# Biases of a gated recurrence as operands of tanh, the weight split shared among engines, and large loads placed between weight chunks

### What does this kernel compute?

```
# layer 0: a gated recurrence over 128 steps (batch 32, width 128)
z = sigmoid(concat(x_t, h) @ Wz + bz)
r = sigmoid(concat(x_t, h) @ Wr + br)
h_cand = tanh(concat(x_t, r * h) @ Wh + bh)
h_new = (1 - z) * h + z * h_cand            # the output of the step
h = tanh(h_new @ Wp + bp) if (t + 1) % 4 == 0 and t < 127 else h_new
# then x = x + shared GEGLU expert + the two best of 12 GEGLU experts (4096 tokens)
# layer 1: h = tanh(x_t @ Wx + h @ Wh + b) over 128 steps, then
#          layernorm, quantized linear, gelu, layernorm, quantized linear, x = x + result
```

### Which lines change?

- The gates' biases and Wp's are loaded as a 128x4 tile gate_b by element-wise DMAs from ScalarE's queue, and given to tanh as its bias; the gate biases of z and r are halved by VectorE first. The products with bias rows x_bias and prop_bias go.
- ScalarE forms the high halves of the weights and the scaled input weights gx by Copy; before, VectorE and GpSimd did. VectorE forms the low halves of w_first first, the rest inside step 0. A tanh on a tile of zeros stands ahead of ScalarE's work.
- GpSimd splits the other biases; the three small loads for them are issued by SyncE and no longer by ScalarE. TensorE waits for the bias moves after group 0 and no longer ahead of it.
- x and the residual are loaded in parts, and from the third part of x on, each later load is issued behind a weight chunk.

```diff
@@ SyncE
-            sp.dma_start(wp_sb[:, :], gru_wp).then_inc(gru_in, 16)
-            sp.dma_start(h_prev[:, :], h0_t).then_inc(h0_in, 16)
+            sp.dma_start(wp_sb[:, :], gru_wp).then_inc(wp_in, 16)
+            sp.dma_start(bias_in[KEPT_ROWS:KEPT_ROWS + 1, :], b2).then_inc(bias_loaded, 16)
+            sp.dma_start(bias_in[KEPT_ROWS + 1:KEPT_ROWS + 2, :], rnn_b.rearrange("k a -> a k")).then_inc(bias_loaded, 16)
+            sp.dma_start(bias_in[KEPT_ROWS + 2:ROWS, :], gru_bp.rearrange("k a -> a k")).then_inc(bias_loaded, 16)
...
             load_weights(0)
             load_weights(1)
-            sp.dma_start(xt_sb[:, first:TOKENS], x_t[:, first:TOKENS]).then_inc(gru_x, 16)
-            sp.dma_start(res[:, :, :], x_tok.rearrange("q (i n) -> q i n", i=QUADS)).then_inc(res_in, 16)
...
+            second = 12 * P
+            sp.dma_start(res[:, 0:QUAD, :], x_tok[:, 0:QUAD * D].rearrange("q (i n) -> q i n", i=QUAD)).then_inc(res_in, 16)
+            sp.dma_start(xt_sb[:, first:second], x_t[:, first:second]).then_inc(gru_x, 16)
+
+            later = [(xt_sb[:, second:TOKENS], x_t[:, second:TOKENS], gru_x2),
...
             for c in range(2, QUADS):
                 sp.wait_ge(w1_lo, c - 1)
                 load_weights(c)
+                if c - 2 < len(later):
+                    dst, src, landed = later[c - 2]
+                    sp.dma_start(dst, src).then_inc(landed, 16)
@@ GpSimd
-            pool.wait_ge(gru_in, 16 * 3)
-            pool.tensor_scalar(gx[:, :, :], g_w[:, 0, :, :], W_SCALE, None, ALU.mult).then_inc(w_scaled, 1)
+
+            pool.wait_ge(bias_loaded, 64)
+            pool.tensor_copy(bias_p[:, 0, :], bias_in[:, :]).then_inc(bias_split, 1)
...
+            pool.tensor_copy(bias_p[:, 2, :], bias_r[:, 1, :]).then_inc(bias_split, 1)
@@ TensorE
-            pe.wait_ge(consts, 12)
-            pe.wait_ge(gru_in, 16 * 3)
-            pe.wait_ge(w_scaled, 1)
-            pe.wait_ge(w_split, 8)
-            pe.wait_ge(bias_moved, 96)
+            pe.wait_ge(consts, 8)
+            pe.wait_ge(gru_in, 16 * 2)
+            pe.wait_ge(gx_ready, 1)
...
-                        x_part(q + 1, o, 2)
-                        prop_bias(o)
+                        x_product(q + 1, o, 2)
...
             gru_quad(0, 0)
+            pe.wait_ge(bias_moved, 96)
+            gru_quad(0, 1)
             pe.wait_ge(gru_x, 16)
-            gru_quad(0, 1)
@@ ScalarE
+            act.dma_start(h_prev[:, :], h0_t).then_inc(first_in, 16)
+            row = FIRST_ROWS + BG_AT // P
+            for g in range(3):
+                act.dma_start(gate_b[:, g:g + 1], bias[row + g:row + g + 1, :].rearrange("r n -> n r")).then_inc(gate_b_in, 16)
+            act.dma_start(gate_b[:, 3:4], gru_bp).then_inc(gate_b_in, 16)
+
+            act.wait_ge(ln_init, 3)
+            act.activation(g_r[:, 0:4], dq[:, :], ACT.Tanh)
+            act.wait_ge(gru_in, 16 * 2)
+            act.activation(w_first[:, 0, :, :], g_w[:, 1, 0:2, :], ACT.Copy, scale=W_SCALE).then_inc(w_high, 1)
+            act.activation(gx[:, :, :], g_w[:, 0, :, :], ACT.Copy, scale=W_SCALE).then_inc(gx_ready, 1)
+            act.activation(w_prod[:, 0, :], g_w[:, 1, 2, :], ACT.Copy, scale=0.25 * W_SCALE).then_inc(w_high, 1)
+            act.activation(w_new[:, 0, 0:3, :], g_w[:, 1, :, :], ACT.Copy, scale=0.5 * W_SCALE).then_inc(w_high, 1)
+            act.wait_ge(wp_in, 16)
+            act.activation(w_new[:, 0, 3, :], wp_sb[:, :], ACT.Copy, scale=0.5 * W_SCALE).then_inc(w_high, 1)
+            act.wait_ge(gate_b_ready, 1)
...
-                    act.activation(g_r[:, :], r_ps[p][:, z_cols(s)], ACT.Tanh, scale=0.5 / W_SCALE).then_inc(r_tanhed, 1)
+                    act.activation(g_r[:, :], r_ps[p][:, z_cols(s)], ACT.Tanh, scale=0.5 / W_SCALE,
+                                   bias=gate_b[:, 1:2]).then_inc(r_tanhed, 1)
@@ VectorE
+            def low_halves():
+                dve.wait_ge(w_high, 2)
+                dve.scalar_tensor_tensor(w_prod[:, 1, :], g_w[:, 1, 2, :], 0.25 * W_SCALE, w_prod[:, 0, :], ALU.mult,
                                          ALU.subtract).then_inc(w_split, 1)
...
+                        if not side:
+                            low_halves()
```

More of the change, by code:

```diff
@@ L111, in build @@
         scale_row = sb("scale_row", [P, P], BF16)
+        gate_b = sb("gate_b", [P, 4])
         wp_sb = sb("wp_sb", [P, P])
@@ L290, in build @@
         w_split = sem("w_split")
+        w_high = sem("w_high")
+        gx_ready = sem("gx_ready")
+        first_in = sem("first_in")
+        gate_b_in = sem("gate_b_in")
+        gate_b_ready = sem("gate_b_ready")
+        wp_in = sem("wp_in")
+        gru_x2 = sem("gru_x2")
+        res_in2 = sem("res_in2")
         hp_ready = sem("hp_ready")
@@ L449, in _ @@
             load_weights(1)
-            sp.dma_start(xt_sb[:, first:TOKENS], x_t[:, first:TOKENS]).then_inc(gru_x, 16)
-            sp.dma_start(res[:, :, :], x_tok.rearrange("q (i n) -> q i n", i=QUADS)).then_inc(res_in, 16)
[L452 to L458, removed]
+            second = 12 * P
+            sp.dma_start(res[:, 0:QUAD, :], x_tok[:, 0:QUAD * D].rearrange("q (i n) -> q i n", i=QUAD)).then_inc(res_in, 16)
+            sp.dma_start(xt_sb[:, first:second], x_t[:, first:second]).then_inc(gru_x, 16)
+            later = [(xt_sb[:, second:TOKENS], x_t[:, second:TOKENS], gru_x2),
+                     (res[:, QUAD:QUADS, :], x_tok[:, QUAD * D:QUADS * D].rearrange("q (i n) -> q i n", i=QUADS - QUAD), res_in2),
+                     (we2_sb[:, :], we2, exp_in),
+                     (be1_sb[:, :], bias[0:FIRST_ROWS, :].rearrange("(e c) n -> e (c n)", c=E_ROWS), exp_in)]
+            later += [(dst[:, :], src, l1_in) for dst, src in ((wx_sb, rnn_wx), (rwh_sb, rnn_wh), (w1_raw, w1_t), (w2_raw, w2_t))]
+            later += [(dst[:, :], src.to_broadcast([P, src.shape[1]]), l1_in)
+                      for dst, src in ((ln1w_sb, ln1_w), (ln1b_sb, ln1_b), (b1_sb, b1), (ln2w_sb, ln2_w), (ln2b_sb, ln2_b))]
+            later += [(b2_col[:, :], b2.rearrange("a n -> n a"), l1_in)]
             for c in range(2, QUADS):
@@ L539, in _ @@
             pool.memset(bias_words[:, ROWS * P // 4:ROWS * P // 2], 0.0).then_inc(bias_zeroed, 1)
-            pool.wait_ge(gru_in, 16 * 3)
-            pool.tensor_scalar(gx[:, :, :], g_w[:, 0, :, :], W_SCALE, None, ALU.mult).then_inc(w_scaled, 1)
+            pool.wait_ge(bias_loaded, 64)
+            pool.tensor_copy(bias_p[:, 0, :], bias_in[:, :]).then_inc(bias_split, 1)
+            pool.wait_ge(bias_split, 1)
+            pool.tensor_tensor(bias_r[:, 0, :], bias_in[:, :], bias_p[:, 0, :], ALU.subtract).then_inc(bias_chain, 1)
+            pool.wait_ge(bias_chain, 1)
+            pool.tensor_copy(bias_p[:, 1, :], bias_r[:, 0, :]).then_inc(bias_split, 1)
+            pool.wait_ge(bias_split, 2)
+            pool.tensor_tensor(bias_r[:, 1, :], bias_r[:, 0, :], bias_p[:, 1, :], ALU.subtract).then_inc(bias_chain, 1)
+            pool.wait_ge(bias_chain, 2)
+            pool.tensor_copy(bias_p[:, 2, :], bias_r[:, 1, :]).then_inc(bias_split, 1)
             pool.iota(iota_e[:, :], [[1, E]], base=0, channel_multiplier=0,
@@ L671, in x_product @@
                           start=(g != 2), stop=False, skip_group_check=True)
[L673 to L679, removed]
             def add(dst, w, v):
@@ L687, in add_high @@
                 add(dst, w[:, 1, g, :], v[:, 0, :])
-            def prop_bias(p):
-                add(zc_ps[p][:, prop_cols], bias3[:, BP_AT:BP_AT + P], scale_row[:, 0:BATCH])
             def shared_up(p, part):
@@ L714, in gru_quad @@
                         pe.wait_ge(hp_hi, q + 1)
+                        if not side:
+                            x_product(0, 0, 1)
+                            pe.wait_ge(w_split, 1)
                         add_high(r_at, w_first, 1, h_prev_p)
-                        add_high(z_at, w_first, 0, h_prev_p)
+                        if side:
+                            add_high(z_at, w_first, 0, h_prev_p)
                         pe.wait_ge(hp_ready, 2 * q + 1)
                         add(r_at, w_first[:, 0, 1, :], h_prev_p[:, 1, :]).then_inc(r_gate, 1)
+                        if not side:
+                            x_product(0, 0, 0)
+                            x_product(0, 0, 2)
+                            add_high(z_at, w_first, 0, h_prev_p)
                         add(z_at, w_first[:, 0, 0, :], h_prev_p[:, 1, :]).then_inc(z_gate, 1)
+                        if not side:
+                            pe.wait_ge(w_split, 5)
                     else:
@@ L743, in gru_quad @@
                     if s == 3 and valid(q + 1):
-                        x_part(q + 1, o, 1)
+                        x_product(q + 1, o, 1)
                     elif side:
@@ L764, in gru_quad @@
                     if s == 3 and valid(q + 1):
-                        x_part(q + 1, o, 0)
+                        x_product(q + 1, o, 0)
                     if s == QUAD - 1 and last:
@@ L791, in turn_h @@
```

(61 more changed lines are left out.)

### Where does the old version spend its time?

How to read it: one execution, slowest core, us unless ns; L and a number is a source line. 1 busy time by engine, 2 the same in 40 slices (tenths; PEclk the granted TensorE clock), 3 DMA queues, 4 the chain that set the end, 5 groups by cost and what they waited for, 6 DMA issues and landing times.

```text
span 697.1 us, 19987 instructions
## 1 busy us (share of the span) xinstructions
PE 594.4 (85%) x5417; PEld 466.0 (67%) x5418; DVE 491.0 (70%) x2327; ACT 308.9 (44%) x1197; POOL 259.8 (37%) x590
## 2 busy tenths in 40 slices
PE   1899999999999999995899999999757889888853
PEld 1666666666666666664789898988646678677632
DVE  3678888888888887887755555555312789898886
ACT  0333333333333333331434344443212688888874
POOL 3045555544455544456000000000056666674221
PEclk9999999999999999997899999999955565767755
DMA  5911111001111110103222121212121111211001
GB/s 152 390 34 32 32 32 32 28 20 32 32 32 32 32 28 20 32 32 115 61 71 76 61 75 60 75 61 74 39 57 53 40 47 54 60 56 49 24 16 30
DMA packets 33908, 39.75 MB, mean 57 GB/s; under 512 B 6706, under 2 KB 30410, under 8 KB 33494
## 3 DMA queue, kind: packets, MB, share of 16 engines
q1 hardware_dynamic: 28912, 30.21, 13.6%
q0 software_dynamic: 4096, 8.40, 4.2%
q10 hardware_dynamic: 870, 0.79, 0.3%
HBM read 23.62 MB, written 13.63 MB: 53 GB/s over the span
## 4 chain that ended last, share of the span: by engine, by line
PE 54%; DVE 17%; issue 10%; ACT 6%; POOL 6%; DMA 3%; SPq 1%; DVEq 1%; ACTq 0%; POOLq 0%
PE bank L682 27%; PE bank L903 12%; POOL we_sb L615 3%; PE bank L694 3%; PE bank L971 2%; PE bank L670 2%; DVE s_act L1333 2%; ACT g_c L1042 2%; DVE g_e_p L1287 2%; DMA we_sb<-slots_out,slot 2%; DVE g_rh_p L1270 2%; PE bank L874 1%; DVE xt_sb L1605 1%; PE bank L938 1%; PE bank L949 1%
## 5 line engine op out<-in xcount | busy, mean ns | idle before, releaser
L615 POOL DMA_INDIRECT we_sb<-slots_out,slot x64 | 66.5, 1040 | 200.4 <-DMA slots_out<-e_y 175.6
L682 PE MATMUL bank<-bias,ones_b 128*128 128x256 bf16 (+1 forms) x434 | 104.8, 249 | 0.0
L1480 DVE SCALAR_TENSOR_TENSOR e_act<-bank,be_col,e_gl 128x256 f32<-128x256 f32 x129 | 54.5, 477 | 54.6 <-ACT e_gl L1103 50.0
L903 PE MATMUL bank<-xg_t,we_sb 128*128 128x256 f16 x774 | 92.8, 275 | 0.0
L903 PEld LDWEIGHTS bank<-xg_t,we_sb 128*128 x774 | 76.4, 99 | 9.0
L971 PEld LDWEIGHTS bank<-r_t,rwh_sb 128*128 128x128 f32 x254 | 62.3, 288 | 28.3 <-ACT r_t L1183 22.8
L597 POOL DMA_INDIRECT slots_in<-h_tok,sent x64 | 73.9, 1155 | 17.4 <-issue 16.9
L971 PE MATMUL bank<-r_t,rwh_sb 128*128 128x32 f32 x254 | 64.5, 344 | 11.7 <-ACT r_t L1183 10.9
L1042 ACT ACTIVATE g_c<-bank 128x32 f32<-128x32 f32 x128 | 25.2, 197 | 101.3 <-PE bank L682 101.3
L565 POOL TENSOR_SCALAR hot_q<-iota_e,tix 128x12 f32<-128x12 f32 x64 | 20.7, 329 | 128.1 <-DVE tix L1326 128.1
L682 PEld LDWEIGHTS bank<-g_rh_p,w_prod 128*128 128x128 f16 x384 | 27.9, 98 | 58.4 <-DVE g_rh_p L1270 24.5
(11 more groups left out here) (214 smaller groups left out, 1448.2 us busy)
## 6 DMA issues: line engine op xcount, KB each, us to landing
xg<-slots_in SPq DMA_DIRECT2D x43, 128.0 KB, 2.1
slots_out<-e_y SPq DMA_DIRECT2D x43, 128.0 KB, 1.9
e_gl<-in_we SPq DMA_DIRECT2D x32, 144.0 KB, 2.2
we_sb<-in_we SPq DMA_DIRECT2D x1, 2304.0 KB
res<-in_x_tok SPq DMA_DIRECT2D x1, 2048.0 KB, 11.9
res<-x SPq DMA_DIRECT2D x16, 128.0 KB
out<-o_sb SPq DMA_DIRECT2D x32, 64.0 KB, 1.7
xt_sb<-in_x_t SPq DMA_DIRECT2D x1, 1792.0 KB, 7.5
```

Source lines behind the costliest of these rows:

```text
L615: pool.indirect_dma_start(out=y_got[:, k, 2 * m + p, :], out_offset=None, in_=slots_out, in_offset=bass.IndirectOffsetOnAxis(ap=slot[:, k, ...
L682: return pe.matmul(dst, w, v, start=False, stop=False, skip_group_check=True)
L903: mm = pe.matmul(ps[:, n * T_ROWS:(n + 1) * T_ROWS], we1_p[:, ds(e * (2 * HR) + (at + w_part * W_LO), P)], xg_t[p][:, x_part, :], start=(n ...
L1480: dve.scalar_tensor_tensor(e_act[p][:, c, :], up_ps[p][n][:, at:at + T_ROWS], be1_col[:, c, ds(i, 1)], e_gl[p][:, c * T_ROWS:(c + 1) * T_R ...
```

### What were the times without the change?

| what | us |
|---|---|
| median of 3 runs | 699.48 (698.13 to 699.83) |
| the profiled execution: its time, its span | 698.97, 697.1 |
| VectorE begins to split the biases, ends | 4.71, 6.40 |
| VectorE's first and last operation on the gate weights: start of one, end of the other | 6.37, 8.67 |
| TensorE's first product starts | 12.85 |
| tanh's table load starts, first tanh starts | 15.25, 16.55 |
| a group of four steps, 47.99 to 57.35 | 9.36 |
| the group before that, 37.94 to 47.99 | 10.05 |
| busy share of the span: TensorE, VectorE, ScalarE, GpSimd | 85%, 70%, 44%, 37% |

### Did it help?

Run time went up by 5.3%.

| kernel | median us | runs | ratio to before | 95% interval |
|---|---|---|---|---|
| before | 699.65 | 4 (698.13 to 700.30) | | |
| changed | 735.82 | 4 (734.64 to 737.56) | 1.0533 | 1.0517 to 1.0549 |

The change makes the kernel 36.2 us slower. The profiled executions have spans of 697.1 and 735.7 us, 38.6 us apart.

The account below looks back on a forecast made before the run. The start was taken as a latency chain, later groups as bound by the TensorE, ScalarE, VectorE ring. Of 9 us gained, a chunk wait eats about 4; later groups add nothing: 699.5 - 5.1 = 694.4 us, range 692.0 to 697.0.

Parts of the forecast that it names:

- The start: Before the recurrence: step 0 some 9 us sooner, ScalarE's wait for weight chunk 0 eats about 4, 5.1 us remain.
- the clock might dip at another place near the start: Near the start TensorE's clock may dip elsewhere; at 0.83 the group in the table took 0.7 us more.
- Tanh keeps its form: In the recurrence's later groups: tanh was taken as unchanged, with no time added.
- in the later groups I expect nothing: Recurrence groups after the start, four steps of 9.36 us each: no change in time expected.
- The bias products hide in TensorE's waits: Later groups: bias products stand where TensorE waits anyway for VectorE's g_rh_p, so removing them changes nothing.
- The large loads have slack: Large loads in the recurrence: many groups of slack, so no time expected from them.
- The way to a slower end: Most groups: fewer products drop TensorE's clock to 0.83, 28 times 0.7 us less 5 us, 714 us; slower 0.03.

### Why was the prediction wrong?

**The main cause.** Given a tile as its bias, the tanh of 128x32 takes 287 ns instead of 197 ns. Two stand in series in each step, and the handover at Wp, the tanh behind every fourth step, has its own. So a group of four steps takes 10.26 us instead of 9.36 us at full clock. In the kernel before, with this operand alone put in (a tile of zeros) and all else kept, the time rose by 30.9 us, from 699.35 to 730.25 us. The 30 groups between the first tanh on Wp's product and the last took 309.4 us there, 283.6 us in the kernel before and 322.5 us in the changed kernel. So the operand makes 25.8 us of the 38.9 us that the changed kernel loses in these groups.

**The second cause.** The other 13.1 us (322.5 - 309.4) come with a lower granted clock of TensorE: 0.79 between 64 and 280 us, where the kernel before and the one with the operand alone had 0.99. The two levels, 1.2 and 2.4 GHz, are both in the changed kernel: a pair of float32 products of the shared expert took 0.78 us at 47.26 us, at a granted clock of 0.50 (46.8 to 47.8 us), and 0.47 us at 48.42 us, at 1.00 (48.2 to 49.2 us).

```profile
47.26 0.78 PE L708 MATMUL bank<-h,ws_sb 128*128 128x128 f32 x2
...
48.42 0.47 PE L708 MATMUL bank<-h,ws_sb 128*128 128x128 f32 x2
```

The lower level spreads over the groups where the bias products are gone. The kernel before with these products left out and nothing else changed went to a clock of 0.90 and 703.98 us. The changed kernel with them and the plain tanh back from group 1 on had 0.99. With the tile operand kept and filler products (of the same size, into a spare part of PSUM) in their place, it had 1.00 between 64 and 165 us and 0.82 from there to 240 us, and took 730.16 us. So the missing products are a cause, but no run shows why the clock is at 0.79 in the changed kernel and at 0.90 where the products are out and the tanh is the plain one, nor why the fillers hold it for a part of the time only. The Trainium skill, TensorE: Matmul & The Clock Gate, Part 1, calls the lower rate the default state, which activity of TensorE releases. By that rule taking products out can cost time, and these runs agree in direction.

Point by point:

- *The start.* The prediction had ScalarE wait for weight chunk 0 behind the six bias moves, and step 2's tanh at 15.6 us, 5.1 us earlier, from 699.5 us to 694.4 us in all. The tanh came at 15.51 us, 5.2 us earlier, with 3.21 us of idle ScalarE put down to that DMA. This step was right. With the products and the plain tanh put back from group 1 on, the changed kernel took 695.47 us, against 699.35 us for the kernel before, so 3.9 us of it reach the end. The first two groups after the start took 0.9 us longer there than before (11.37 and 10.27 us against 10.73 and 10.02 us), with a granted clock of 0.85 between 25 and 35 us, where the kernel before had 1.00 (24 to 34 us). That the clock might dip at another place near the start was in the prediction, with 0.7 us for a group.
- *"Tanh keeps its form."* This is the step that failed, and with it "in the later groups I expect nothing": the term for the later groups stood at 0, and the operand alone cost 30.9 us, 25.8 us of it in these 30 groups. It was taken for granted that a tanh reads its bias at no cost. The page of the kernel before held a hint of the price; these two groups read the same shape out of PSUM, one with a tile as bias and one without, though they differ in function (Gelu and Copy) and output type too (busy us, mean ns of one):

```profile
L1103 ACT ACTIVATE e_gl<-bank,be_col 128x256 f32<-128x256 f32 x129 | 51.8, 471 | 18.1 <-PE bank L903 18.1
...
L1092 ACT ACTIVATE xg_t<-bank 128x256 f16<-128x256 f32 x43 | 16.5, 383 | 77.7 <-PE bank L874 77.7
```

  The difference is 88 ns; tanh showed 90 ns. Two of them in each of 128 steps are 23 us, over four times the gain that was forecast. The Trainium skill, ScalarE: Activation LUTs, under What ACT_TABLE_LOAD costs, states it outright: each [128,1] pointer operand adds about 93 ns to an ACTIVATE. The trace agrees, with 90 ns.
- *The bias products hide in TensorE's waits.* Right for the latency: taking them out made no group shorter than 9.33 us, against 9.32 us at the shortest before. But they were not free to remove, as the clock shows.
- *The large loads have slack.* Right: with them in their new places, and the products and the plain tanh back, groups took 9.36 us.
- *The way to a slower end.* The prediction named the clock, at 0.7 us a group, 714 us in all, and gave slower a chance of 0.03. The clock did fall. Its 13.1 us over 30 groups are 0.44 us each, on top of the operand's cost, which was not named. The low chance for it had no row behind it.

Of the 38.6 us between the two spans, 3.3 us lie behind the first recurrence's last tanh, where no operation has the new operand. The kernel with the operand alone shows 3.0 us there too. In both somewhat over half of it is lost before the routed experts begin: from the last tanh of a candidate (g_c) to ScalarE's first copy of an expert's tokens (xg_t) it takes 18.2 us in the changed kernel and 17.9 us with the operand alone, against 16.3 us before. The granted clock in the 10 us behind that tanh is 0.50 and 0.72, against 0.83. What causes it was not tested.

### What carries over to other kernels?

In this recurrence, bound by latency, moving a bias from a product that hides in a wait to an operand of the ScalarE operation in the ring was a bad trade. Before such a move, look for a pair of operations on the same page, with and without the operand, and multiply by the number in series. Work in TensorE's waits that looks free to remove may be what holds its clock; in a kernel that already carries filler products (whose results nobody reads), treat removed products as removed filler. The early start is worth having by itself: with the tile operand in group 0 alone, and the products and the plain tanh behind it, the kernel was 3.9 us faster than before.

### What did the hardware show that was not expected?

- A tile operand of 128x1 adds 90 ns to a tanh of 128x32, whether it holds biases or zeros, and spaces back-to-back tanh 0.18 to 0.19 us apart instead of 0.09 to 0.10 us (135.42 to 135.60 us with the operand, against 200.81 to 200.91 us without).
- The share of time for which TensorE shows as busy does not order the runs by clock. Between 64 and 280 us it was busy for 198.5 us with the operand alone, at clock 0.99, for 205.9 us with the products out, at 0.90, and for 199.7 us in the changed kernel, at 0.79.
- The changed kernel with filler products where the bias products had stood ran at clock 1.00 from 64 to 165 us and at 0.82 from there to 240 us, in groups that do the same work. What tips it over is open. These fillers have the size of the bias products but did not do the same: with the bias products and the operand both in place the clock was 0.99 between 64 and 280 us, with the fillers and the operand 0.91.
